# Turning a one-hot and gathering its gatings in one product per tile, with the sum on ScalarE

### Which function is being tuned?

```python
h = _layernorm(x) * (1 + cb) + sb
affinity = softmax(einsum('bsd,ed->bse', h, gate_w)).transpose(0, 2, 1)
gating, idx = top_k(affinity, k)            # k = 128 of 512 tokens, 8 experts
x_in = h[bidx, idx]
y = silu(x_in @ w_gate.T) * (x_in @ w_up.T) @ w_down.T
out = zeros_like(h).at[bidx, idx].add(gating[..., None] * y)
x = x + gb * out
```

### What was edited?

The affinity's parts move into a tile `turning`. It holds, for each tile of tokens and each group of four experts, 12 columns of parts and behind them a 128-column identity. For three of the four tiles, one product with the one-hot as weights and the columns from the expert's own parts to the end of the identity as moving operand gives the gatings and the turned one-hot in f32. The last tile keeps its transpose in bf16, and has one product of 3 columns for the gatings. ScalarE copies the turned tiles in two copies and sums the 12 gating terms of a slot in an activation with an accumulator; VectorE's reduce goes. GpSimd fills the identities at the start. Only the first WIDE (4) experts have rows spread from parts, so `own_parts` and `aff_rows` shrink.

```diff
+FOUR = E // 2 * PARTS
+TURNING = FOUR + 128
+LAST_GATING = (T - 1) * TURNING
+LAST_TURNED = LAST_GATING + 4
...
-        aff_parts = sb("aff_parts", [128, T, E, PARTS], BF16)
-        own_parts = sb("own_parts", [E * PARTS, E], BF16)
-        aff_rows = sb("aff_rows", [E * PARTS, S], BF16)
+        turning = sb("turning", [128, T, 2, TURNING], BF16)
+        gating_terms = sb("gating_terms", [128, T, PARTS])
+        own_parts = sb("own_parts", [WIDE * PARTS, WIDE], BF16)
+        aff_rows = sb("aff_rows", [WIDE * PARTS, S], BF16)
...
+            pool.wait_ge(ident_ready, 2)
             pool.memset(minus_half[:, :], -0.5).then_inc(consts, 1)
             pool.memset(ones_b[:, :], 1.0).then_inc(consts, 1)
             pool.memset(later[:, :], 1.0).then_inc(consts, 1)
             pool.memset(own_parts[:, :], 1.0).then_inc(own_steps, 1)
+            pool.tensor_copy(turning[:, :, :, FOUR:TURNING].rearrange("p t f n -> p (t f) n"),
+                             ident_b[:, :].unsqueeze(1).to_broadcast([128, 2 * T, 128])).then_inc(turning_ready, 1)
...
                 turned_to = onehot_t[:, e % 2, :] if e < E - 1 else onehot_last[:, :]
-                act.copy(turned_to, bank[:, 6, 0:S // 2].bitcast(BF16)).then_inc(onehot_t_ready, 1)
+                first = FOUR - e % (E // 2) * PARTS
+                by_tile = bank[:, 6:8, :].rearrange("p k n -> p (k n)")[:, 0:T * TURNING].rearrange("p (t n) -> p t n", t=T)
+                act.copy(turned_to[:, 0:S - 128].rearrange("p (t n) -> p t n", t=T - 1), by_tile[:, 0:T - 1, first:first + 128])
+                act.copy(turned_to[:, S - 128:S],
+                         bank[:, 6, LAST_TURNED:LAST_TURNED + 64].bitcast(BF16)).then_inc(onehot_t_ready, 1)
+                act.activation(gating_terms[:, :, :], by_tile[:, :, 0:PARTS], ACT.Identity,
+                               accum_out=gating[:, e, :]).then_inc(gating_ready, 1)
...
                 if e:
                     pe.wait_ge(onehot_t_ready, e)
+                    pe.wait_ge(gating_ready, e)
                 else:
+                    pe.wait_ge(turning_ready, 1)
                     pe.wait_ge(aff_rows_ready, 1)
-                turned = bank[:, 6, 0:S // 2].bitcast(BF16)
-                for t in range(T):
-                    last = pe.transpose(turned[:, t * 128:(t + 1) * 128], onehot[:, e % 2, t, :], ident_b[:, :])
-                last.then_inc(onehot_turned, 1)
-                if e:
-                    pe.wait_ge(gating_ready, e)
-                if e >= 2:
-                    pe.wait_ge(y_ready_e, e - 1)
-                for t in range(T):
-                    last = pe.matmul(bank[:, 5, HALF:HALF + PARTS], onehot[:, e % 2, t, :],
-                                     aff_parts[:, t, e, :], start=(t == 0), stop=(t == T - 1))
-                last.then_inc(gating_summed, 1)
+                four, n = divmod(e, E // 2)
+                for t in range(T - 1):
+                    pe.matmul(bank[:, 6, t * TURNING:(t + 1) * TURNING - n * PARTS], onehot[:, e % 2, t, :],
+                              turning[:, t, four, n * PARTS:TURNING], start=True, stop=True)
+                pe.matmul(bank[:, 6, LAST_GATING:LAST_GATING + PARTS], onehot[:, e % 2, T - 1, :],
+                          turning[:, T - 1, four, n * PARTS:(n + 1) * PARTS], start=True, stop=True)
+                pe.transpose(bank[:, 6, LAST_TURNED:LAST_TURNED + 64].bitcast(BF16), onehot[:, e % 2, T - 1, :],
+                             ident_b[:, :]).then_inc(onehot_turned, 1)
...
-                    dve.wait_ge(gating_summed, e - 1)
+                    dve.wait_ge(onehot_turned, e - 1)
...
-            def sum_gating(e):
-                dve.wait_ge(gating_summed, e + 1)
-                if e:
-
-                    dve.wait_ge(down_done, e)
-                dve.tensor_reduce(gating[:, e, :], bank[:, 5, HALF:HALF + PARTS].unsqueeze(1),
-                                  AX.X, ALU.add).then_inc(gating_ready, 1)
```

More of the change, by code:

```diff
@@ L253, in build @@
         free = [sem(f"free{k}") for k in range(ROTATING)]
+        turning_ready = sem("turning_ready")
         consts_zeroed, ident_ready, consts, blanks = (sem(n) for n in (
@@ L278, in build @@
             "early_spread", "early_beats", "early_fixed", "early_below"))
-        gathered, onehot_turned, gating_summed, gating_ready, x_exp_ready, onehot_t_ready = (sem(n) for n in (
-            "gathered", "onehot_turned", "gating_summed", "gating_ready", "x_exp_ready", "onehot_t_ready"))
+        gathered, onehot_turned, gating_ready, x_exp_ready, onehot_t_ready = (sem(n) for n in (
+            "gathered", "onehot_turned", "gating_ready", "x_exp_ready", "onehot_t_ready"))
         gate_full, up_full, silu_done, inner_done = (sem(n) for n in (
@@ L388, in _ @@
             pool.affine_select(out=own_parts[:, :], in_=own_parts[:, :], compare_op=ALU.is_ge, fill=0.0, base=0,
-                               pattern=[[-PARTS, E]], channel_multiplier=1).then_inc(own_steps, 1)
+                               pattern=[[-PARTS, WIDE]], channel_multiplier=1).then_inc(own_steps, 1)
             pool.wait_ge(own_steps, 2)
             pool.affine_select(out=own_parts[:, :], in_=own_parts[:, :], compare_op=ALU.is_ge, fill=0.0,
-                               base=PARTS - 1, pattern=[[PARTS, E]], channel_multiplier=-1).then_inc(own_steps, 1)
+                               base=PARTS - 1, pattern=[[PARTS, WIDE]], channel_multiplier=-1).then_inc(own_steps, 1)
             def rotate_late(which):
@@ L466, in split_affinity @@
                 pool.wait_ge(aff_ready, 3)
-                pool.tensor_copy(aff_parts[:, :, :, 0], affinity[:, :, :]).then_inc(apart, 1)
+                parts = turning[:, :, :, 0:FOUR].rearrange("p t f (e n) -> p t f e n", n=PARTS)
+                whole = affinity[:, :, :].rearrange("p t (f e) -> p t f e", f=2)
+                rest = aff_rest[:, :, :].rearrange("p t (f e) -> p t f e", f=2)
+                pool.tensor_copy(parts[:, :, :, :, 0], whole).then_inc(apart, 1)
                 pool.wait_ge(apart, 1)
-                pool.tensor_tensor(aff_rest[:, :, :], affinity[:, :, :], aff_parts[:, :, :, 0], ALU.subtract).then_inc(apart, 1)
+                pool.tensor_tensor(rest, whole, parts[:, :, :, :, 0], ALU.subtract).then_inc(apart, 1)
                 pool.wait_ge(apart, 2)
-                pool.tensor_copy(aff_parts[:, :, :, 1], aff_rest[:, :, :]).then_inc(apart, 1)
+                pool.tensor_copy(parts[:, :, :, :, 1], rest).then_inc(apart, 1)
                 pool.wait_ge(apart, 3)
-                pool.tensor_tensor(aff_parts[:, :, :, 2], aff_rest[:, :, :], aff_parts[:, :, :, 1], ALU.subtract).then_inc(apart, 1)
+                pool.tensor_tensor(parts[:, :, :, :, 2], rest, parts[:, :, :, :, 1], ALU.subtract).then_inc(apart, 1)
             pool.wait_ge(in_rope[1], 16)
@@ L668, in take_gathered @@
                 turned_to = onehot_t[:, e % 2, :] if e < E - 1 else onehot_last[:, :]
-                act.copy(turned_to, bank[:, 6, 0:S // 2].bitcast(BF16)).then_inc(onehot_t_ready, 1)
+                first = FOUR - e % (E // 2) * PARTS
[5 more added lines that the diff above has]
+                               accum_out=gating[:, e, :]).then_inc(gating_ready, 1)
             act.wait_ge(parts_turned, 1)
-            act.copy(aff_rows[:, :], bank[0:E * PARTS, 6, 0:S // 2].bitcast(BF16)).then_inc(aff_rows_ready, 1)
+            act.copy(aff_rows[:, :], bank[0:WIDE * PARTS, 6, 0:S // 2].bitcast(BF16)).then_inc(aff_rows_ready, 1)
             take_gathered(0)
@@ L986, in spread_affinity @@
                     pe.wait_ge(rows_copied, 1)
-                    last = pe.matmul(bank[:, 0, :], own_parts[:, e:e + 1].to_broadcast([E * PARTS, 128]),
+                    last = pe.matmul(bank[:, 0, :], own_parts[:, e:e + 1].to_broadcast([WIDE * PARTS, 128]),
                                      aff_rows[:, :], start=True, stop=True)
@@ L994, in turn_parts @@
                 for t in range(T):
-                    last = pe.transpose(bank[0:E * PARTS, 6, t * 64:(t + 1) * 64].bitcast(BF16),
-                                        aff_parts[:, t, :, :].rearrange("p e n -> p (e n)"), ident_b[:, :])
+                    last = pe.transpose(bank[0:WIDE * PARTS, 6, t * 64:(t + 1) * 64].bitcast(BF16),
+                                        turning[:, t, 0, 0:FOUR], ident_b[:, :])
                 last.then_inc(parts_turned, 1)
@@ L1442, in _ @@
                     place_tokens(e + 1)
-                sum_gating(e)
                 if e == 0:
```

### What does the profiler show before the change?

How to read it: one execution, slowest core, us unless ns; L and a number is a source line. 1 busy time by engine, 2 the same in 40 slices (tenths; PEclk the granted TensorE clock), 3 DMA queues, 4 the chain that set the end, 5 groups by cost and what they waited for, 6 DMA issues and landing times. The chain is left out here.

```text
span 104.8 us, 4010 instructions; the slowest of 8 cores (104.5 to 104.8 us)
## 1 busy us (share of the span) xinstructions
PE 94.3 (90%) x1611; PEld 79.9 (76%) x1611; DVE 76.6 (73%) x267; ACT 53.2 (51%) x123; POOL 35.8 (34%) x90
## 2 busy tenths in 40 slices
PE   0289799989999999999999988899999999999980
PEld 0267498956998668688989744789999999999940
DVE  4882949899976298796356599849689898898141
ACT  4173638371566825547899529743243234432600
POOL 6060061886045620222039756100312404314300
PEclk9999999999999999999999999999999999999999
DMA  2876000002204285233525500003999440000001
GB/s 41 225 171 216 0 6 0 0 3 47 84 6 125 25 226 137 27 115 120 131 61 160 160 1 0 0 9 66 177 155 335 176 114 18 6 0 0 9 0 50
DMA packets 4346, 8.40 MB, mean 80 GB/s; under 512 B 612, under 2 KB 1124, under 8 KB 4328
## 3 DMA queue, kind: packets, MB, share of 16 engines
q1 hardware_dynamic: 4184, 8.13, 29.6%
q10 hardware_dynamic: 144, 0.01, 0.1%
HBM read 8.00 MB, written 0.14 MB: 78 GB/s over the span
## 5 line engine op out<-in xcount | busy, mean ns | idle before, releaser
L1229 DVE TENSOR_REDUCE maxima<-bank 128x1 f32<-128x384 f32 (+3 forms) x44 | 25.7, 635 | 6.9 <-PE bank L749 6.7
L561 ACT ACTIVATE probs<-bank 128x512 f32<-128x512 f32 (+1 forms) x44 | 21.2, 570 | 11.0 <-PE bank L763 10.9
L434 POOL TENSOR_SCALAR_AFFINE_SELECT probs<-probs 128x512 f32<-128x512 f32 x15 | 9.4, 641 | 22.5 <-ACT probs L561 22.4
L745 PE MATMUL bank<-k_sets,q_pairs 32*128 32x256 f32 (+3 forms) x128 | 13.7, 461 | 1.2 <-ACT k_sets L541 0.8
L763 PE MATMUL bank<-q_pairs,k_sets 32*128 32x128 f32 x320 | 13.4, 284 | 0.0
L763 PEld LDWEIGHTS bank<-q_pairs,k_sets 32*128 32x128 f32 x320 | 11.3, 186 | 0.7 <-issue 0.4
L820 PE MATMUL bank<-probs,v_sb 128*32 128x128 f32 x320 | 10.2, 275 | 0.0
L511 POOL CAST y_parts<-y 128x64 bf16<-128x64 f32 x7 | 1.7, 238 | 24.4 <-DVE y L1433 24.4
L1066 PE MATMUL bank<-x_exp,weights 128*128 128x128 f32 x64 | 9.2, 287 | 0.3 <-ACT x_exp L663 0.3
L745 PEld LDWEIGHTS bank<-k_sets,q_pairs 32*128 32x128 f32 x128 | 7.0, 184 | 3.1 <-issue 2.6
L820 PEld LDWEIGHTS bank<-probs,v_sb 128*32 128x32 f32 x320 | 8.3, 110 | 1.2 <-DVE maxima L1229 0.4
(11 more groups left out here) (165 smaller groups left out, 177.8 us busy)
## 6 DMA issues: line engine op xcount, KB each, us to landing
weights<-in_expert_w SPq DMA_DIRECT2D x16, 320.0 KB, 3.2
aff_wide<-aff_kept SPq DMA_DIRECT2D x4, 256.0 KB, 6.9
rope_sb<-in_rope SPq DMA_DIRECT2D x2, 256.0 KB, 6.7
x_sb<-in_x SPq DMA_DIRECT2D x1, 256.0 KB, 3.7
attn_sb<-in_attn_w SPq DMA_DIRECT2D x1, 256.0 KB, 3.7
wmod_sb<-in_wmod SPq DMA_DIRECT2D x1, 256.0 KB, 6.8
wmod_sb<-in_wmod SPq DMA_DIRECT2D x1, 128.0 KB, 3.6
attn_sb<-in_attn_w SPq DMA_DIRECT2D x1, 128.0 KB, 6.6
```

The lines of the kernel that those rows point to most:

```text
L434: last = pool.affine_select(out=w, in_=w, compare_op=ALU.is_ge, fill=0.0, base=0, pattern=[[0, RT], [1, 128]], channel_multiplier=-1)
L561: act.activation(probs[:, slot_of(u), i, 0:width(u)], bank[:, bank_of("exp", u, i), 0:width(u)], ACT.Exp, scale=SCALE).then_inc(free[bank_ ...
L745: last = pe.matmul(at[:, n, :], q_pairs[rt, j // 2, t * 128:(t + 1) * 128], k_sets[rt, j, 0:128 * (t + 1)], start=(n == 0), stop=False)
L1229: dve.tensor_reduce(to, scores, AX.X, ALU.max).then_inc(free[bank_of("max", u, i)], 1)
```

### What were the times without the change?

| | before |
|---|---|
| median of 3 runs | 106.6 us (106.49 to 106.61) |
| the profiled execution's own time | 106.64 us |
| its span | 104.8 us |
| PE busy | 94.3 us (90%) |
| PEld busy | 79.9 us (76%) |
| DVE busy | 76.6 us (73%) |
| ACT busy | 53.2 us (51%) |
| POOL busy | 35.8 us (34%) |

### Did it help?

Run time went up by 1.0%.

| | before | after |
|---|---|---|
| median of 4 runs | 106.6 us (106.49 to 106.77) | 107.94 us (107.58 to 108.11) |
| ratio, with 95% interval | | 1.0104 (1.0075 to 1.0133): slower, by 1% |
| profiled execution's own time | 106.64 us | 107.58 us |
| spans of the eight cores in it | 104.5 to 104.8 us | 104.2 to 104.7 us |
| own time less the slowest span | 1.84 us | 2.88 us (all four: 2.88, 3.01, 3.13, 3.44) |

The kernel became slower by 1.3 us, and the span, from the first instruction to the last, did not grow: in the profiled executions the longest went from 104.8 to 104.7 us and the shortest from 104.5 to 104.2 us. The loss lies outside the span.

A forecast was written before the change was run, and what follows sets the result against it. The prediction took TensorE to bound the kernel, with VectorE limiting the gain. From 106.6 us it took 0.5 for fewer TensorE products and added 0.1 for expert 0's delay: 106.2 us, range 105.7 to 106.6.

The forecast's parts named there:

- TensorE bounds the experts' part: From 67 us on, TensorE's groups follow each other without a gap; an expert in the steady part takes 4.20 us.
- The eight products become five: TensorE's turning of the one-hot and gating sum, for seven experts: gain 0.07 us an expert, 0.5 us in all.
- the count from end to end: TensorE's eight products took 0.30 us from end to end, the five would take 0.26: a gain of 0.04 an expert.
- the one from start to start: TensorE's eight products took 0.39 us from start to start, held up by weight loads: gain up to 0.12 an expert.
- The limit of 0.14 us an expert: VectorE's beats ended at 86.24, the count's weights loaded from 86.30: the loop can give only about 0.14 us an expert.
- VectorE's shed reduce: VectorE sheds 0.15 us an expert, but the reduce ended before the product it then waited for: no gain.
- ScalarE's longer turn: ScalarE's copy of 0.59 us becomes four pieces of about 1.2 us, fitting its wait of over 0.9 us for the gate.
- GpSimd's copy: GpSimd's new copy of 1024 elements falls into 2.75 us of idle time at the start.
- the 0.1 us for expert 0: ScalarE's copy would end near 69.45, after the spreading product's start at 69.34: costs 0.1 to 0.2 us once.
- The strongest way to slower: TensorE gains only 0.04 an expert; ScalarE delays expert 0 and one silu per expert by 0.1: about 107.0 us; slower 0.12.

### Why was the prediction wrong?

The prediction was 106.2 us, with a range of 105.7 to 106.6 and a chance of 0.68 for faster. The kernel took 107.94 us against 106.6, ratio 1.0104 (1.0075 to 1.0133).

**The main cause.** Instructions reach an engine in blocks, and the change shortened two streams (VectorE by 15 recorded instructions, TensorE by 24 products and their weight loads) so far that each one's fetch of its next block moved out of the span. Before, those blocks came at 97.0 to 97.4 us and 97.6 to 101.6 us, while the engines still worked. After, VectorE's comes at 105.9 to 106.4 us on all cores and TensorE's at 106.3 to 106.9 us on seven of eight, in the closing barriers and the reset of the semaphores. The time behind the span went from 1.8 to 3.07 us, while the span of the slowest core did not grow (104.8 us before, 104.7 after). Putting 15 one-column memsets and 23 one-column products back near the start brought it to 1.73 us, with all the new work still in; the time stayed at 108.19 us, as the slowest span grew to 106.4 us, most of it by a stop of TensorE of 1.6 us near 82 us. Lengthening VectorE's stream alone leaves 2.76 us (TensorE's block still late), TensorE's alone 2.13 us (VectorE's still late); in the three executions of the latter whose span did not grow the kernel took 107.07 to 107.21 us. The kernel before, only with VectorE's eight reduces left out, became slower, 107.08 us, with its spans unchanged and 0.37 us more behind them.

The Trainium skill, in "Runtime: NRT & Kernel Launch", section "Instruction fetch mechanics", says that the instruction memory is refilled in blocks of 16 KiB, 256 instructions, and that crossing a boundary costs "one DMA tail-bump, mostly hidden". The traces agree on TensorE's block, 16,384 bytes, 13 of them in the slowest core's span before and 12 after. The queue on which VectorE's late block stands, q14, moved 8,192 bytes at a time, half of that. "Mostly hidden" holds in the experts' part of the kernel before, where on its slowest core the products wait only for `x_exp`, `inner` and `y`; a crossing behind the span cost 0.4 us (VectorE) and about 1.0 us (TensorE) here, and one that came late near 81 us stopped TensorE for 1.6 us. The Trainium skill, in "The ~15µs preamble/postamble breakdown" of the same page, lists a barrier, a reset of semaphores and another barrier after a kernel. The traces show that order here, and that this stretch grew: the first barrier ends 1.15 us after the span instead of 0.77, the last at up to 2.56 instead of 2.00.

**TensorE bounds the experts' part, and one expert takes 4.20 us.** Right. The chain after is still TensorE without a gap.

**The eight products become five and gain 0.07 us an expert, 0.5 us in all.** The mechanism was right, the size was not. The five take 0.27 us against 0.30, and an expert went from 4.202 to 4.168 us: a gain of 0.034 us. So the count from end to end (0.04) was right, and the one from start to start (up to 0.12), which the prediction let weigh in, was not. Over the eight cores the median time at which the output is issued went from 102.47 to 102.19 us, 0.28 us sooner. That is the whole gain of the change. The limit of 0.14 us an expert that the prediction saw in VectorE was not reached.

**VectorE's shed reduce of 0.15 us brings nothing.** Right for its duration. That its absence could cost something was not seen: eight instructions fewer and their waits moved the block boundary, worth 0.4 us.

**ScalarE's longer turn fits in the steady part, and delays expert 0 by 0.1 to 0.2 us.** The first half was right. The turn was mis-sized: its four pieces end in 0.81 us, since each starts before the last ends, not in 1.2. Expert 0 was not delayed: its spreading product starts 1.30 us after the gate, against 1.29 before.

**GpSimd's copy falls into idle time.** Right: it took 1.03 us, and 1.86 us of idle time were left.

**The step that failed** is the sum itself, 106.6 less 0.5 plus 0.1: it takes the path inside the span for the whole change, and has nothing for what follows the span. The 1.8 us between the span and the time were taken as a constant; they grew by 1.27 us, over four times the gain of 0.28. Inside the sum the term of 0.5 us was too large as well, and the 0.1 us for expert 0 did not come. The strongest way to slower that it named, about 107.0 us by ScalarE's delay, was not what happened either.

**What stays open.** With both streams lengthened at their ends instead, the kernel took 107.43 us; the time behind the span was 1.8 to 1.9 us in three executions and 2.2 to 2.3 in four, and no run tells why. How TensorE's late block costs its 1.0 us is not seen: with it alone late, the last recorded barrier ends 2.05 us after the span, 0.1 later than before. Its cost is known only from the time less the span and from the three executions above. On six cores of the changed kernel a further block of instructions came at 106.7 to 107.2 us, and none of the variants of the kernel before has it. ScalarE's stream is 24 recorded instructions longer, but whether the block is ScalarE's was not tried; with the two other streams lengthened at the start, one core shows it and no cost of it is left. Why TensorE's block comes up to 3.8 us later on one core than on another near 80 us was not tried. And no run had the changed work with all blocks in harmless places, so the 0.28 us that the change gains on its own is read from the traces, not from a time.

### What carries over to other kernels?

Compare the time with the slowest span first: where they part, the path inside the span does not hold the cause. With changes of a per cent or less, look at when the last block of instructions of each engine is fetched, as removing or adding instructions moves it behind the span (0.4 to 1.0 us here) or beside the output's transfer (up to 0.6 us longer here). Padding the streams with instructions that cost nothing tells this apart from the work itself, if the padding stands behind the stretch whose fetches must stay where they are.

### What was not expected of the hardware?

- An instruction left out can cost time: 106.7 became 107.08 us with eight reduces fewer on an engine off the path.
- TensorE can stop in the middle of ten products that wait for nothing. The profile calls it "issue" (1.6 us here), and on the core where it stood, the block of instructions came at 81.3 us instead of 77.6. The seven stops of this kind, in three kernels, all ended 2.2 to 2.5 us after the fetch began.
- The output's store took 1.36 to 1.40 us in the kernel before, and 1.90, 1.97 and 2.04 us on the three cores, in three padded kernels, on which TensorE's block came 0.3 to 0.4 us after the store was issued. With the block 0.2 to 0.4 us ahead of that it took from 1.36 to 1.81 us, and 1.36 to 1.40 wherever the block was further away. That the block is what stretches the store was not tried by itself.
- ScalarE's two copies, activation and accumulator read, 0.48, 0.27, 0.20 and 0.21 us long, ended within 0.81 us.
